# Output stage in chunks of seven tiles, full 128-wide second pieces, and zeros written by VectorE

**Trace summary.** How to read it: one execution, slowest core, us unless ns; L and a number is a source line. 1 busy time by engine, 2 the same in 40 slices (tenths; PEclk the granted TensorE clock), 3 DMA queues, 4 the chain that set the end, 5 groups by cost and what they waited for, 6 DMA issues and landing times. The chain is left out here.

```text
span 4156.6 us, 115368 instructions
## 1 busy us (share of the span) xinstructions
PE 3839.1 (92%) x25478; PEld 3028.2 (73%) x25479; DVE 3616.9 (87%) x9462; ACT 3200.6 (77%) x10415; POOL 2713.1 (65%) x2782
## 2 busy tenths in 40 slices
PE   6899999999998699999999999999999999929999
PEld 3455555555556388888888888888888888828885
DVE  5699999999977599999999999999999999957773
ACT  3699999999974288888888888888888888826661
POOL 0677777777740377777777777777777777526650
PEclk8899999999997799999999999999999999959995
DMA  6333333333331333343333333333333333337761
GB/s 203 86 71 71 70 70 71 70 70 70 71 85 27 92 104 107 107 108 108 107 107 105 108 108 108 108 106 105 108 108 108 107 106 106 84 117 223 214 179 39
DMA packets 491208, 428.23 MB, mean 103 GB/s; under 512 B 261906, under 2 KB 396668, under 8 KB 491004
## 3 DMA queue, kind: packets, MB, share of 16 engines
q0 software_dynamic: 119808, 204.63, 19.5%
q1 hardware_dynamic: 364140, 212.80, 18.3%
q10 hardware_dynamic: 7184, 9.93, 0.8%
HBM read 324.76 MB, written 92.43 MB: 100 GB/s over the span
## 5 line engine op out<-in xcount | busy, mean ns | idle before, releaser
L689 POOL DMA_INDIRECT e_msg<-table_src,e_ends x832 | 845.2, 1016 | 446.6 <-issue 274.1
L699 POOL DMA_INDIRECT e_far<-table_dst,e_ends x832 | 821.8, 988 | 253.6 <-issue 233.8
L280 POOL DMA_INDIRECT e_rows<-table,e_src x832 | 816.4, 981 | 251.2 <-issue 191.9
L732 PE MATMUL psum<-ident,e_q 128*128 128x128 f32 (+1 forms) x4992 | 704.7, 278 | 114.8 <-ACT e_t L843 88.4
L843 ACT COPY e_t<-psum 128x512 f32<-128x512 f32 (+1 forms) x1248 | 688.6, 587 | 149.3 <-PE psum L732 148.3
L732 PEld LDWEIGHTS psum<-ident,e_q 128*128 128x128 f32 (+1 forms) x4992 | 552.2, 139 | 280.7 <-ACT e_t L843 238.2
L333 PE MATMUL psum<-e_msg,e_sel 128*128 128x384 f32 x2048 | 730.8, 500 | 1.5 <-DVE agg L454 1.5
L333 PEld LDWEIGHTS psum<-e_msg,e_sel 128*128 128x128 f32 x2048 | 368.9, 190 | 264.4 <-issue 57.9
L386 ACT ACTIVATE e_msg<-e_wsv,e_sh 128x64 f32<-128x64 f32 x1536 | 391.2, 335 | 2.7 <-DVE e_wsv L432 2.6
L377 ACT ACTIVATE e_x<-e_rows,e_sh 128x160 f32 x1024 | 351.3, 416 | 0.1
L1212 PE MATMUL psum<-s_rhs,s_sel 128*128 x2048 | 297.5, 307 | 50.2 <-ACT s_rhs L1239 28.2
(11 more groups left out here) (251 smaller groups left out, 9383.2 us busy)
## 6 DMA issues: line engine op xcount, KB each, us to landing
values<-e_outv SPq DMA_DIRECT2D x208, 320.0 KB
s_value<-values SPq DMA_DIRECT2D x208, 320.0 KB, 3.4
e_rows<-table,e_src POOLq DMA_INDIRECT x832
e_rbf<-in_ea_q SPq DMA_DIRECT2D x208, 64.0 KB
e_msg<-table_src,e_ends POOLq DMA_INDIRECT x832
e_far<-table_dst,e_ends POOLq DMA_INDIRECT x832
agg<-n_zero ACTq DMA_DIRECT2D x1, 9600.0 KB, 39.0
e_y<-in_ea_g SPq DMA_DIRECT2D x208, 36.0 KB
```

Of the source, the lines that this page charges most:

```text
L280: pool.indirect_dma_start(out=rows[:, par, lane, :], out_offset=None, in_=k.table0[:, :], in_offset=bass.IndirectOffsetOnAxis(ap=src[:, pa ...
L689: pool.indirect_dma_start(out=msg[:, par, lane, :], out_offset=None, in_=k.table_src[:, :], in_offset=bass.IndirectOffsetOnAxis(ap=ends[:, ...
L699: pool.indirect_dma_start(out=far[:, slot, lane, :], out_offset=None, in_=k.table_dst[:, :], in_offset=bass.IndirectOffsetOnAxis(ap=ends[: ...
L732: ins = pe.transpose(turn_ps[bank][0:m, lane * P:(lane + 1) * P], src[:, lane, lo:lo + m], k.ident[:, :])
```

**Old kernel.**

| | before |
|---|---|
| time, median of 3 runs | 4162.55 us (4161.48 to 4164.49) |
| the profiled execution: own time, span | 4158.4 us, 4156.6 us |
| busy: PE, PE weight load | 92%, 73% of the span |
| busy: DVE, ACT, POOL | 87%, 77%, 65% of the span |
| mean granted TensorE clock | 0.957 |
| DMA | 428.23 MB, mean 103 GB/s |

**Computes.**

```python
# first node stage: normalised features times the first weights
h = relu(layernorm(x))
xs, xv = h_s @ W1_s, h_v @ W1_v                 # gathered per edge later
agg = segment_sum(msg, dst, num_segments=n)     # starts from zeros
# middle stage: update by agg, then the tables of the second layer
x = x + h + gated(agg @ W2 + h @ Wsc)
h = relu(layernorm(x));  s_n, v_n = equiv_layernorm(h)
table_src, table_dst = [s_n @ Ws, v_n @ Wv] for src and dst
# output stage
alpha = ex / (den[dst] + 1e-16)
out = x + h + segment_sum(alpha * value, dst) @ Wp
```

**Patch.** Four things change. In all three stages the second transpose takes the last 128 columns of a tile in place of the last 32, and the second product takes 128 rows; the weights of the second piece move to rows 96 to 127 (`UP` is 96) and the rows above them are zero, so that the columns taken twice add nothing. ScalarE then copies a tile's two pieces in one instruction. `output` is written out for all 49 tiles: VectorE divides seven tiles in one instruction, in place, three and four PSUM banks take the place of two and two, and a store writes seven tiles. In `node0` VectorE clears `agg0` a tile at a time behind each `emit`, and the DMA goes. In `between` the scaling of the vector part of a tile (96 columns) goes from VectorE to ScalarE.

```diff
+UP = 2 * P - D
+def place(sp, sem, tile, row, col, w, up=0):
...
         c = (row + r) // P
+        q = (row + r) % P + c * up
...
 def output(k, sums, wt, s_weights, n_weights):
+    C, T, TP = 7, 3, 4
...
+        turn_ps, prod_ps = [k.bank(q) for q in range(T)], [k.bank(T + q) for q in range(TP)]
...
+                for c in range(NCH):
+                    lo, hi = c * C, (c + 1) * C
+                    if hi < W:
+                        sp.wait_ge(s_out, hi)
+                        store(lo, hi, P, s_store[c % 2])
+                    else:
+                        sp.wait_ge(s_out, hi - 1)
+                        store(lo, hi - 1, P, s_store[c % 2])
+                        sp.wait_ge(s_out, hi)
+                        store(hi - 1, hi, N - (W - 1) * P, s_store[c % 2])
...
-                    pe.transpose(turn_ps[t][:, 0:P], stage[:, par, 0:P], k.ident[:, :])
-                    pe.transpose(turn_ps[t][0:D - P, P:2 * P], stage[:, par, P:D], k.ident[:, :]).then_inc(s_turn, 1)
+                    pe.transpose(turn_ps[t][:, 0:P], sums[:, w, 0:P], k.ident[:, :])
+                    pe.transpose(turn_ps[t][:, P:2 * P], sums[:, w, D - P:D], k.ident[:, :]).then_inc(s_turn, 1)
...
-                    pe.matmul(prod_ps[t][:, 0:D], turned[0:D - P, t, P:2 * P], wt[0:D - P, 1, :],
+                    pe.matmul(prod_ps[w % TP][:, 0:D], turned[:, w % T, P:2 * P], wt[:, 1, :],
                               start=False, stop=True).then_inc(s_prod, 1)
...
-                    act.copy(turned[:, t, 0:P], turn_ps[t][:, 0:P]).then_inc(s_turned, 1)
-                    act.copy(turned[0:D - P, t, P:2 * P], turn_ps[t][0:D - P, P:2 * P]).then_inc(s_turned, 1)
+                    act.copy(turned[:, t, :], turn_ps[t][:, 0:2 * P]).then_inc(s_turned, 1)
...
+                def scale(c):
+                    by_head = sums[:, run(c), 0:D].rearrange("p j (h n) -> p j h n", h=HEADS)
+                    dve.tensor_tensor(by_head, by_head,
+                                      bc(rden[:, run(c), :].rearrange("p j (h b) -> p j h b", b=1), [P, C, HEADS, D // HEADS]),
+                                      ALU.mult).then_inc(s_scaled, 1)
...
+                scale(0)
+                scale(1)
+                for w in range(W):
+                    emit(w)
+                    if w % C == 2 and w // C + 2 < NCH:
+                        scale(w // C + 2)
...
 def node0(k):
...
-                    if w == 3:
-                        act.wait_ge(s_zero, 3)
-                        act.dma_start(k.agg0[:, :, :], bc(zero[:, :, :], [P, W + 1, AGG0])).then_inc(s_cleared, 16)
...
                     emit(w)
+                    link.note(dve.memset(k.agg0[:, w:w + 1, :], 0.0))
...
 def between(k):
...
+                def norm_v(w):
+                    act.wait_ge(s_rs_e, w // C + 1)
+                    act.mul(agg[:, w, D + S0:2 * D], agg[:, w, S0:D], rs_e[:, 1, w:w + 1]).then_inc(s_norm_v, 1)
...
-                    dve.tensor_scalar(agg[:, w, D + S0:2 * D], agg[:, w, S0:D], rs_e[:, 1, w:w + 1], None,
-                                      ALU.mult).then_inc(s_norm, 1)
```

More of the change, by code:

```diff
@@ L176, in settle @@
         self.eng.wait_ge(self.sem, self.n if n is None else n)
-def place(sp, sem, tile, row, col, w):
+UP = 2 * P - D
+def place(sp, sem, tile, row, col, w, up=0):
     n, done, r = w.shape[0], 0, 0
@@ L183, in place @@
         m = min(n - r, P - (row + r) % P)
-        q = (row + r) % P
         c = (row + r) // P
+        q = (row + r) % P + c * up
         sp.dma_start(tile[q:q + m, c, col:col + w.shape[1]], w[r:r + m, :]).then_inc(sem, 16)
@@ L1293, in output @@
     nc, a, W = k.nc, k.a, WINDOWS
+    C, T, TP = 7, 3, 4
+    NCH = W // C
+    run = lambda c: slice(c * C, (c + 1) * C)
     with ExitStack() as ctx:
@@ L1296, in output @@
         rden = sb("rden", [P, W, HEADS])
-        stage = sb("stage", [P, 4, D])
-        turned = sb("turned", [P, 2, 2 * P])
-        outb = sb("outb", [P, 4, D])
+        turned = sb("turned", [P, T, 2 * P])
+        outb = sb("outb", [P, 2 * C, D])
         s_chain = k.sem("o_chain")
-        s_stage, s_turn, s_turned, s_prod, s_out = [k.sem("o_" + n) for n in ("stage", "turn", "turned", "prod", "out")]
-        s_store = [k.sem(f"o_store{q}") for q in range(4)]
-        turn_ps, prod_ps = [k.bank(0), k.bank(1)], [k.bank(2), k.bank(3)]
+        s_scaled, s_turn, s_turned, s_prod, s_out = [k.sem("o_" + n) for n in ("scaled", "turn", "turned", "prod", "out")]
+        s_store = [k.sem(f"o_store{q}") for q in range(2)]
+        turn_ps, prod_ps = [k.bank(q) for q in range(T)], [k.bank(T + q) for q in range(TP)]
         with nc.Block() as block:
@@ L1307, in _, with store @@
             def _(sp):
[L1308 to L1316, removed]
+                def store(lo, hi, m, sem):
+                    out = a["out"][lo * P:(hi - 1) * P + m, :]
+                    if m == P:
+                        sp.dma_start(out.rearrange("(j p) d -> p j d", p=P),
+                                     outb[:, lo % (2 * C):lo % (2 * C) + hi - lo, :]).then_inc(sem, 16)
+                    else:
+                        sp.dma_start(out, outb[0:m, lo % (2 * C), :]).then_inc(sem, 16)
@@ new lines, in _ @@
+                for c in range(NCH):
[3 more added lines that the diff above has]
+                        store(lo, hi, P, s_store[c % 2])
+                    else:
+                        sp.wait_ge(s_out, hi - 1)
+                        store(lo, hi - 1, P, s_store[c % 2])
+                        sp.wait_ge(s_out, hi)
+                        store(hi - 1, hi, N - (W - 1) * P, s_store[c % 2])
+                for q in range(2):
+                    sp.wait_ge(s_store[q], 16 * ((NCH - q + 1) // 2) + (16 if q == (NCH - 1) % 2 else 0))
@@ L1318, in _ @@
             @block.tensor
             def _(pe):
[L1320 to L1323, removed]
-                    pe.transpose(turn_ps[t][:, 0:P], stage[:, par, 0:P], k.ident[:, :])
-                    pe.transpose(turn_ps[t][0:D - P, P:2 * P], stage[:, par, P:D], k.ident[:, :]).then_inc(s_turn, 1)
[L1327 to L1331, removed]
-                    pe.matmul(prod_ps[t][:, 0:D], turned[0:D - P, t, P:2 * P], wt[0:D - P, 1, :],
-                              start=False, stop=True).then_inc(s_prod, 1)
@@ L1335, in step, with turn @@
[L1335 to L1343, removed]
+                def turn(w):
+                    t = w % T
+                    pe.wait_ge(s_scaled, w // C + 1)
+                    wait(pe, s_turned, w - T + 1)
+                    pe.transpose(turn_ps[t][:, 0:P], sums[:, w, 0:P], k.ident[:, :])
+                    pe.transpose(turn_ps[t][:, P:2 * P], sums[:, w, D - P:D], k.ident[:, :]).then_inc(s_turn, 1)
@@ new lines, in product @@
+                def product(w):
+                    pe.wait_ge(s_turned, w + 1)
+                    wait(pe, s_out, w - TP + 1)
+                    pe.matmul(prod_ps[w % TP][:, 0:D], turned[:, w % T, 0:P], wt[:, 0, :], start=True, stop=False)
+                    pe.matmul(prod_ps[w % TP][:, 0:D], turned[:, w % T, P:2 * P], wt[:, 1, :],
+                              start=False, stop=True).then_inc(s_prod, 1)
+                for w in range(W + 1):
+                    if w < W:
+                        turn(w)
+                    if w == 1:
+                        pe.wait_ge(s_weights, n_weights)
+                    if w > 0:
+                        product(w - 1)
@@ L1345, in _ @@
             @block.scalar
             def _(act):
[L1347 to L1350, removed]
-                    act.copy(turned[:, t, 0:P], turn_ps[t][:, 0:P]).then_inc(s_turned, 1)
-                    act.copy(turned[0:D - P, t, P:2 * P], turn_ps[t][0:D - P, P:2 * P]).then_inc(s_turned, 1)
-                sweep(act, W, evacuate, unroll=4)
+                for w in range(W):
+                    t = w % T
+                    act.wait_ge(s_turn, w + 1)
+                    wait(act, s_prod, w - T + 1)
+                    act.copy(turned[:, t, :], turn_ps[t][:, 0:2 * P]).then_inc(s_turned, 1)
@@ L1358, in _, with emit @@
                 link = Chain(dve, s_chain)
+                def scale(c):
[3 more added lines that the diff above has]
+                                      ALU.mult).then_inc(s_scaled, 1)
+                def emit(w):
+                    c = w // C
+                    dve.wait_ge(s_prod, w + 1)
+                    wait(dve, s_store[c % 2], 16 * (c // 2))
+                    o, ps = outb[:, w % (2 * C), :], prod_ps[w % TP]
+                    dve.tensor_tensor(o[:, 0:S0], ps[:, 0:S0], k.resid[:, w, 0:S0], ALU.add)
+                    dve.tensor_tensor(o[:, S0:D].rearrange("p (m c) -> p c m", c=3), ps[:, S0:D].rearrange("p (c m) -> p c m", c=3),
+                                      k.resid[:, w, S0:D].rearrange("p (c m) -> p c m", c=3), ALU.add).then_inc(s_out, 1)
@@ L1418, in load_weights @@
             r = 40 * h
```

(73 more changed lines are left out.)

**Predicted.** The prediction took TensorE and its clock to bound the output stage. Gains of 35 us there, 14 in the middle stage and 5 in the first sum to 54: 4162.6 - 54 = 4108 us, range 4088 to 4138.

**After the run.** New time over old: 0.978, so faster.

| | before | after |
|---|---|---|
| time, median of 4 runs | 4163.05 us (4161.48 to 4164.49) | 4070.80 us (4066.81 to 4072.75) |
| ratio, 95% interval | | 0.978 (0.9768 to 0.9791) |
| the profiled execution: span | 4156.6 us | 4065.0 us |
| mean granted clock | 0.957 | 0.975 |

Where the 91.6 us between the two profiled spans lie is read from marks: the first start of an instruction that opens each stage, of the same line in each trace.

The account below looks back on a forecast made before the run.

Parts of the forecast that it names:

- forecast of faster: Whole kernel: faster by over 0.2%, chance 0.92; within 0.05, slower 0.03.
- The clock in the output stage: Output stage: granted clock rises from 0.50 as beside the full pieces in the middle stage's update half; stage gains 35 us.
- Cold nothing is won: Output stage: the streamed columns stay, so full pieces gain nothing while the clock is at 0.50, 1.95 us a tile.
- The tile of 1.15 us at 2.4 GHz: Output stage: tile falls from 1.95 us by the table half's ratio, 2.26 to 1.27 us; 39 us, less about 4.
- The middle stage: Table half: some 20 tiles ran cold; warm, VectorE limits, freed of 12.8 us of scaling; 0.7 us a tile, 14 us.
- The first stage: Zeros' DMA and most of a 16.1 us VectorE wait go; 50 memsets add some 15 us; gain counted as 5 us.
- The strongest way to the other side: Clock stays at 0.50 despite full pieces, memsets lie on the first stage's path; time about 4172 us; slower: 0.03.

**Why the forecast of faster was right and its size wrong.**

**The main cause.** 53.4 of the 91.6 us between the two profiled executions lie in the output stage. There a product with 32 rows of weights between matmuls with 128 rows cost TensorE twice: the weights were no longer loaded behind the running matmul (a tile of 1.98 us in place of 1.50 at the same 1.2 GHz), and the stage stayed at 1.2 GHz (0.76 us a tile at 2.4 GHz after the change). With only that product set back to 32 rows in the output stage, the stage went from 49.4 to 104.6 us and the time from 4070.8 to 4121.6 us (one run). With the transpose alone set back to 32 columns it stayed at 49.0 us. So of the two narrow pieces of a tile, the transpose of 32 columns and the product of 32 rows, only the product matters. Why the clock stayed low with it is not shown.

**The clock in the output stage: right.** The forecast was that the clock rises as it does in the update half of the middle stage, whose pieces are full. It reached 1.00 after some four tiles at 0.50; with narrow pieces TensorE was busy 40.00 of 40 us and stayed at 0.50. Right for the most part was also that the pieces carry this stage: set into the old kernel alone, they took it from 102.8 to 61.2 us.

**"Cold nothing is won": wrong, the step that failed.** Of the 38 us by which the forecast was short, 18.4 lie in the output stage and 13.5 in the first stage. The columns that stream through TensorE are the same, and the forecast took the tile at 1.2 GHz ("cold") to be the same too. Measured at a clock of 0.50 it is 1.98 us with 32 rows and 1.50 us with 128. The 0.33 us of idle weight load at each change of rows are in the trace of before; the engine counted as busy there all the same, since the modelled ends of the matmuls reach over them. 49 tiles of 0.48 us are 23 us at 1.2 GHz.

**The tile of 1.15 us at 2.4 GHz ("warm"): mis-sized, for the same reason.** It came from the ratio of warm to cold in the table half of the middle stage, where both tiles held 32-row products. Measured: 0.76 us. 49 times the 0.39 us between is 19 us; the stage gave 53.4 us where 35 were forecast.

**The middle stage: the number right, in part by luck.** 14 us were forecast, for some 20 tiles that go from 1.2 to 2.4 GHz and for VectorE freed of a scaling; 13.9 were measured. But the same code took 178.8 and 188.0 us in two traces of before, and 161.3 to 166.4 us in five traces of after (164.9 in the one compared), so the gain is known only to be some 12 to 27 us. With 32 rows put back there and in the first stage the middle stage took 184.7 us, as with the code of before: the gain is that of the rows. The scaling moved from VectorE to ScalarE won nothing that shows by itself; whether it counts once the rows are full was not tried. The clock there is still only 0.71 to 0.91 over most of the table half.

**The first stage: mis-sized, 5 us forecast, 18.5 measured.** The forecast set 15 us of memsets against the 16.1 us of one wait for a store, as if the DMA of zeros cost no more than that wait. With that DMA put back and the memsets gone the first stage took 10.7 us longer, so by that one trace the DMA costs 10.7 us more than the memsets. They took 18.5 us, 378 ns each; part of that can have filled time in which VectorE stood idle before (it was busy 5.99 of 20 us in one stretch), but how much is not shown: no run left out both, and after the change VectorE is full there (19.12 of 20 us). The forecast also took 1.35 us a tile for TensorE's floor, which again held 32 rows; with 32 rows put back the stage lost 4.5 us. The 3.3 us left were not taken apart; two traces with the code of before differ by 5.3 us in this stage.

**The strongest way to the other side** was a clock that stays at 0.50. No stage with full pieces stayed there, though the table half of the middle stage still fell to 0.50 for some us at a time.

**What stays open.** The stages with unchanged code came out 5.8 us shorter, 3.8 of them in edge stage 2. That is no more than this stage varies: it took 2256.9 to 2261.3 us in five traces with the code of after and 2260.7 and 2262.7 in two with that of before. The kernel with the zeros' DMA put back lost 78 us in the same stage, and no run tells why. Why the clock stays at 1.2 GHz with 32-row products in the output stage, and not in the first stage, is open too.

**What to carry to other kernels.**

Look for matmuls of few rows between matmuls of 128 rows, and compare the start of their weight load with the start of the matmul before: a gap with no releaser on both sides of them, on an engine that counts as fully busy, is time that padding with zero rows can give back, and the clock may follow. A tile that mixes the two is no yardstick for one that doesn't. A DMA is not priced by its longest wait: here 18.5 us of memsets came out 10.7 us cheaper than a DMA whose longest wait was 16.1 us.

**What the runs showed of the hardware.**

- In the output stage TensorE, busy 40.00 of 40 us, stayed at a granted 0.50 (1.2 GHz) when one product in a tile had 32 rows, and rose to 1.00 (2.4 GHz) within about 9 us of the stage's start when all had 128. In the first stage it was at 1.00, busy 20.00 of 20 us, with 32-row products as well; there the full product streams 352 columns and the narrow one 64, in place of 160 each. The table half of the middle stage, with 320 and 64, shows both clocks, and no run tells what makes the difference. The Trainium skill, in "TensorE: Matmul & The Clock Gate", section "What's actually happening", has activity release the throttle; of two stretches that the profile shows fully busy, one stayed throttled here, so the busy share of the profile did not tell the two apart.
- Weight loads: 32 columns in place of 128 left the tile the same (1.49 and 1.50 us at 0.50); 32 rows in place of 128 made it 1.98 us, with the weight load idle 0.33 us at each of the two changes of rows.
- One DMA issued by ScalarE in the first stage, in place of VectorE's memsets, came with 25 stalls of about 2.6 us before one ScalarE instruction in a loop more than 1000 us later, in a stage that took 78 us longer. The cause was not tried.
